# Four result buffers instead of two in a routed feed-forward kernel, and PSUM banks of their own for the last two tiles

**Profiler page.** The page is one execution under the profiler, slowest core; times in us unless marked ns, Lnnn a source line. Parts: engine busy times, 40 slices in busy tenths (PEclk is TensorE's granted clock), DMA queues, the critical chain, the costliest instruction groups (busy, mean ns, idle before and its releaser), DMA issues.

```text
span 287.6 us, 6683 instructions
## 1 busy us (share of the span) xinstructions
PE 274.6 (95%) x2019; PEld 243.4 (85%) x2019; DVE 197.0 (69%) x755; ACT 164.3 (57%) x404; POOL 134.1 (47%) x224
## 2 busy tenths in 40 slices
PE   7789999999999999999978999999999999989995
PEld 7578889898899989888766888888898889869984
DVE  1658555676877776776766867776776666655895
ACT  2247777787677666557522455666655556545530
POOL 8104876668687784445671013333334433334100
PEclk9999999999999999999989999999999999999999
DMA  7379639434334111111132323333333333371386
GB/s 232 33 184 412 210 105 266 116 90 132 113 97 127 37 40 38 40 38 59 57 112 75 76 59 112 99 107 111 96 111 110 96 114 109 99 326 57 112 292 220
DMA packets 24029, 35.38 MB, mean 123 GB/s; under 512 B 8027, under 2 KB 14811, under 8 KB 23611
## 3 DMA queue, kind: packets, MB, share of 16 engines
q1 hardware_dynamic: 17392, 24.69, 27.9%
q0 software_dynamic: 3408, 9.41, 9.2%
q10 hardware_dynamic: 3195, 0.85, 1.5%
HBM read 22.07 MB, written 12.87 MB: 121 GB/s over the span
## 4 chain that ended last, share of the span: by engine, by line
PE 84%; DMA 6%; DVE 4%; issue 1%; ACT 1%; another core or an unknown queue 1%; ACTq 0%; SPq 0%; DVEq 0%
PE psum L1128 14%; PE psum L1129 13%; PE psum L1130 13%; PE psum L1199 13%; PE psum L1134 8%; PE psum L1188 6%; PE psum L1153 6%; PE psum L1215 5%; DMA results<-probs_t,place 2%; PE psum L1182 2%; DMA rows<-in_wv 2%; PE psum L1233 2%; DMA value_rows<-hid 1%; DMA v_rows<-value_rows 1%
## 5 line engine op out<-in xcount | busy, mean ns | idle before, releaser
L501 POOL DMA_INDIRECT results<-probs_t,place x39 | 37.4, 959 | 78.8 <-ACT probs_t L602 78.8
L1199 PEld LDWEIGHTS psum<-vals,probs_t 128*128 128x128 f32 x320 | 37.9, 192 | 3.1 <-issue 2.6
L464 POOL DMA_INDIRECT lists<-rows,dest x32 | 31.9, 996 | 18.5 <-DVE dest L825 11.3
L1199 PE MATMUL psum<-vals,probs_t 128*128 128x51 f32 x320 | 39.9, 274 | 0.2 <-DVE vals L687 0.2
L473 POOL TENSOR_TENSOR w_lo<-w_stage,w_hi 128x256 fp32r<-128x256 f32 x54 | 37.7, 732 | 3.6 <-ACT w_hi L540 3.4
L1128 PE MATMUL psum<-w_lo,x_hi 128*128 (+1 forms) x82 | 35.9, 438 | 0.0
L587 ACT ACTIVATE act_s<-psum,share 128x256 f32<-128x256 f32 x39 | 18.5, 474 | 30.3 <-issue 24.9
L921 DVE TENSOR_TENSOR h_lo<-psum,h_hi 128x256 fp32r<-128x256 f32 x47 | 19.9, 424 | 20.3 <-ACT h_hi L515 20.2
L864 DVE TENSOR_REDUCE row_max<-psum 128x16 f32<-128x1232 f32 x16 | 23.0, 1440 | 14.2 <-PE psum L1130 13.0
L1129 PE MATMUL psum<-w_hi,x_lo 128*128 (+1 forms) x82 | 32.4, 396 | 0.0
L1130 PE MATMUL psum<-w_hi,x_hi 128*128 (+1 forms) x82 | 32.4, 395 | 0.0
(11 more groups left out here) (199 smaller groups left out, 708.7 us busy)
## 6 DMA issues: line engine op xcount, KB each, us to landing
w_stage<-in_ffn SPq DMA_DIRECT2D x27, 256.0 KB, 3.0
probs<-lists SPq DMA_DIRECT2D x39, 131.0 KB
w_hi<-results SPq DMA_DIRECT2D x2, 1024.0 KB, 6.4
w_hi<-results SPq DMA_DIRECT2D x8, 256.0 KB, 4.8
out_x<-resid SPq DMA_DIRECT2D x7, 256.0 KB, 2.6
lists<-pad_rows SPq DMA_DIRECT2D x1, 1048.0 KB, 7.1
resid<-in_x SPq DMA_DIRECT2D x1, 1024.0 KB, 11.2
x_t<-in_xt SPq DMA_DIRECT2D x1, 896.0 KB, 9.4
```

The lines of the kernel that those rows point to most:

```text
L464: pool.indirect_dma_start(lists, bass.IndirectOffsetOnAxis(ap=dest[:, n:n + 1], axis=0), rows[:, cols(slot, ROW)], None).then_inc(scat[slo ...
L501: pool.indirect_dma_start(results, bass.IndirectOffsetOnAxis(ap=place[:, j:j + 1], axis=0), y_rows[:, cols(par)], None).then_inc(b_out[par ...
L1199: last = mm(o_b[:, head_base(c) * HV:(head_base(c) + VHEADS) * HV], probs_t[:, cols(c, P)], vals[:, cols(batch * CHUNKS + c, VHEADS * HV)] ...
```

**Old kernel.**

- three runs, us: 287.42, 287.88, 459.03
- median, us: 287.88
- profiled execution: its time, us: 289.36
- profiled execution: its span, us: 287.6
- busy in the span: TensorE, VectorE, ScalarE, GpSimd: 95%, 69%, 57%, 47%
- granted TensorE clock, mean of the span: 0.994

**Computes.**

```
xf = layernorm(x)                                    # 2048 tokens x 256
scores = sigmoid(xf @ gate_w.T);  sel = top_k(scores + expert_bias, 2)
for each (token, chosen expert e):                   # 4096 pairs
    r = xf[token] * score
    h = silu(r @ w1[e].T) * (r @ w3[e].T)            # 256 hidden
    y = (h @ w2[e].T) * score
    out[token] += y
out += silu(xf @ sw1.T) * (xf @ sw3.T) @ sw2.T       # the shared expert, every token
x = x + out
```

**Patch.**

`y_rows` gets four buffers (`RESULT_BUFS = 4`), with four semaphores `b_out0` to `b_out3`, four dump areas and four copies of the token's number in each list row, which grows from 262 to 264 words. ScalarE's wait is now for the scatter four list tiles back. SyncE loads four counts before the lower results, and VectorE works them out with five small instructions instead of three, right after item 4. GpSimd writes four instead of two columns of places for the unused rows. Items 53 and 54 (tiles 14 and 15) get the banks `y_b` and `ht_b`, which the expert stage has finished with, in place of `o_b` and `a_b`; item 53 waits for the last expert tile to be read, item 54 for nothing of this kind.

```
-LIST_BUFS = 4
+LIST_BUFS = RESULT_BUFS = 4
+ROW = ID + RESULT_BUFS
...
-    late_y = o_b, a_b
+    late_y = (o_b, a_b) * 3
...
+    late_y += y_b, ht_b
...
-            sp.wait_ge(s["lower_step"], 3)
-            scattered_before = [sp.value_load(lower_i[0:1, par:par + 1], min_val=8 * (TOKENS // P),
-                                              max_val=16 * ((TILES_B + 1) // 2)) for par in range(2)]
+            sp.wait_ge(s["lower_step"], RESULT_BUFS + 1)
+            scattered_before = [sp.value_load(lower_i[0:1, n:n + 1], min_val=16 * (TOKENS // P // RESULT_BUFS),
+                                              max_val=16 * -(-TILES_B // RESULT_BUFS)) for n in range(RESULT_BUFS)]
             sp.wait_ge(b_out[0], scattered_before[0])
             sp.wait_ge(b_out[1], scattered_before[1])
+            sp.wait_ge(b_out[2], scattered_before[2])
+            sp.wait_ge(b_out[3], scattered_before[3])
...
-            for par in range(2):
-                sp.wait_ge(b_out[par], 16 * ((TILES_B + 1 - par) // 2))
+            for n in range(RESULT_BUFS):
+                sp.wait_ge(b_out[n], 16 * len(range(n, TILES_B, RESULT_BUFS)))
...
-            for a, extra in ((ID_EVEN, 0), (ID_ODD, P)):
-                pool.iota(pad_rows[:, a:a + 1], pattern=[[0, 1]], base=RESULTS + extra, channel_multiplier=1,
+            for n in range(RESULT_BUFS):
+                pool.iota(pad_rows[:, ID + n:ID + n + 1], pattern=[[0, 1]], base=RESULTS + n * P, channel_multiplier=1,
...
-                par = j % 2
+                buf = j % RESULT_BUFS
                 pool.wait_ge(s["b_y"], j + 1)
                 pool.indirect_dma_start(
                     results, bass.IndirectOffsetOnAxis(ap=place[:, j:j + 1], axis=0),
-                    y_rows[:, cols(par)], None).then_inc(b_out[par], 16)
+                    y_rows[:, cols(buf)], None).then_inc(b_out[buf], 16)
...
-                    need(act, b_out[j % 2], (j - j % 2) * 8)
-                    act.activation(y_rows[:, cols(j % 2)], y_b[:, 0:DIM], ACT.Copy,
+                    need(act, b_out[j % RESULT_BUFS], 16 * (j // RESULT_BUFS))
+                    act.activation(y_rows[:, cols(j % RESULT_BUFS)], y_b[:, 0:DIM], ACT.Copy,
...
-                y = y_b if t < EARLY else late_y[t % 2]
+                y = y_b if t < EARLY else late_y[t - EARLY]
...
-            ts(lower_f[:, 0:1], ends, P / 2, ROUNDING_2, ALU.add, ALU.add).then_inc(s["lower_step"], 1)
-            ts(lower_f[:, 1:2], ends, -P / 2, ROUNDING_2, ALU.add, ALU.add).then_inc(s["lower_step"], 1)
-            dve.wait_ge(s["lower_step"], 2)
-            ts(lower_i[:, :], lower_f[:, :], -ROUNDING_2, 16.0 / (2 * P), ALU.add, ALU.mult).then_inc(s["lower_step"], 1)
+            for n in range(RESULT_BUFS):
+                ts(lower_f[:, n:n + 1], ends, float(P * (RESULT_BUFS - 1 - 2 * n) // 2), ROUNDING_Y,
+                   ALU.add, ALU.add).then_inc(s["lower_step"], 1)
+            dve.wait_ge(s["lower_step"], RESULT_BUFS)
+            ts(lower_i[:, :], lower_f[:, :], -ROUNDING_Y, 16.0 / (RESULT_BUFS * P),
+               ALU.add, ALU.mult).then_inc(s["lower_step"], 1)
...
-                if half == 0 and n >= LATE + 2:
-
-                    pe.wait_ge(s["b_added"], shared_tile(n) - 1)
+                if half == 0:
+
+                    if LATE + 2 <= n < ITEMS - 2:
+                        pe.wait_ge(s["b_added"], shared_tile(n) - 1)
+                    elif n == ITEMS - 2:
+                        pe.wait_ge(s["b_y"], TILES_B)
                 a = EXPERTS * EW + KT * UP + half * DIM
-                return product(late_y[u][:, 0:DIM], [v[:, cols(u, P)] for v in late_h[(m - LATE) % 4]],
+                return product(late_y[n - LATE][:, 0:DIM], [v[:, cols(u, P)] for v in late_h[(m - LATE) % 4]],
```

More of the change, by code:

```diff
@@ L48 @@
 REGION = TOKENS + P
-EXPERT, SCORE, ID_EVEN, ID_ODD = DIM, DIM + 2, DIM + 4, DIM + 5
-ROW = DIM + 6
+EXPERT, SCORE, ID = DIM, DIM + 2, DIM + 4
 ROW_BUFS = 8
-LIST_BUFS = 4
+LIST_BUFS = RESULT_BUFS = 4
+ROW = ID + RESULT_BUFS
 RESULTS = TOPK * TOKENS
@@ L90 @@
 ROUNDING = float(P << 23)
-ROUNDING_2 = float(2 * P << 23)
+ROUNDING_Y = float(RESULT_BUFS * P << 23)
 WARM_UP = 7
@@ L179, in layer_kernel @@
     lists = nc.dram_tensor("lists", [EXPERTS * REGION + P, ROW], F32, kind="Internal").ap()
-    results = nc.dram_tensor("results", [RESULTS + 2 * P, DIM], F32, kind="Internal").ap()
+    results = nc.dram_tensor("results", [RESULTS + RESULT_BUFS * P, DIM], F32, kind="Internal").ap()
     resid = sb("resid", TILES * DIM)
@@ L257, in layer_kernel @@
     limit_p, twice_p = sb("limit_p", 1), sb("twice_p", 1)
-    lower_f, lower_i = sb("lower_f", 2), sb("lower_i", 2, I32)
+    lower_f, lower_i = sb("lower_f", RESULT_BUFS), sb("lower_i", RESULT_BUFS, I32)
     column_i, row_i = sb("column_i", 1, I32), sb("row_i", 1, I32)
@@ L283, in layer_kernel @@
     list_rows = probs[:, 0:LIST_BUFS * ROW]
-    y_rows = probs_t[:, 0:2 * DIM]
-    expert_f, twice, no_place = (probs_t[:, 2 * DIM + n * TILES_B:2 * DIM + (n + 1) * TILES_B] for n in range(3))
+    y_rows, of_tiles = probs_t[:, 0:RESULT_BUFS * DIM], probs_t[:, RESULT_BUFS * DIM:]
+    expert_f, twice, no_place = (of_tiles[:, cols(n, TILES_B)] for n in range(3))
     lower_tiles, higher_tiles = (v3(w_hi[:, cols(n, TILES * DIM)].bitcast(F32), TILES) for n in range(TOPK))
@@ L308, in layer_kernel @@
         "x2_high x2_low b_in0 b_in1 b_in2 b_in3 b_t_ps b_x_high b_x_low b_h_ps b_silu b_hid b_ht_ps b_h_high b_h_low b_y_ps "
-        "b_added b_y b_mine b_share b_meta b_out0 b_out1 lower_step lower_in0 lower_in1 lower_sum "
+        "b_added b_y b_mine b_share b_meta b_out0 b_out1 b_out2 b_out3 lower_step lower_in0 lower_in1 lower_sum "
         "c_in0 c_in1 c_in2 c_in3 c_in4 c_in5 c_in6 c_in7 c_sum c_out").split()}
     w_in, scat = [s[f"w_in{n}"] for n in range(STAGES)], [s[f"scat{n}"] for n in range(ROW_BUFS)]
-    b_in, b_out = [s[f"b_in{n}"] for n in range(LIST_BUFS)], [s["b_out0"], s["b_out1"]]
+    b_in, b_out = [s[f"b_in{n}"] for n in range(LIST_BUFS)], [s[f"b_out{n}"] for n in range(RESULT_BUFS)]
     c_in, lower_in = [s[f"c_in{n}"] for n in range(len(SUM_GROUPS))], [s["lower_in0"], s["lower_in1"]]
@@ L349, in _ @@
                 if n == PADS_WITH:
-                    sp.wait_ge(s["pads_done"], 4)
+                    sp.wait_ge(s["pads_done"], 2 + RESULT_BUFS)
                     first_rows = lists[0:EXPERTS * REGION, :].rearrange("(e r) c -> r e c", e=EXPERTS)[0:P]
@@ L436, in _ @@
                 pool.memset(pad_rows[:, a:b], value).then_inc(s["pads_done"], 1)
-            pool.iota(dump[:, :], pattern=[[0, (TILES_B + 1) // 2], [P, 2]], base=RESULTS, channel_multiplier=1,
+            pool.iota(dump[:, :], pattern=[[0, -(-TILES_B // RESULT_BUFS)], [P, RESULT_BUFS]], base=RESULTS, channel_multiplier=1,
                       allow_small_or_imprecise_dtypes=True).then_inc(s["dumps"], 1)
-            for a, extra in ((ID_EVEN, 0), (ID_ODD, P)):
-                pool.iota(pad_rows[:, a:a + 1], pattern=[[0, 1]], base=RESULTS + extra, channel_multiplier=1,
+            for n in range(RESULT_BUFS):
+                pool.iota(pad_rows[:, ID + n:ID + n + 1], pattern=[[0, 1]], base=RESULTS + n * P, channel_multiplier=1,
                           allow_small_or_imprecise_dtypes=True).then_inc(s["pads_done"], 1)
@@ L812, in placed_ids @@
                 meta = rows[:, slot * ROW:(slot + n) * ROW].rearrange("p (t c) -> p t c", t=n)
-                dve.tensor_copy(meta[:, :, ID_EVEN:ID_ODD + 1],
-                                ids[:, first:first + n].unsqueeze(2).to_broadcast([P, n, 2])).then_inc(s["place_step"], 1)
+                dve.tensor_copy(meta[:, :, ID:ROW],
+                                ids[:, first:first + n].unsqueeze(2).to_broadcast([P, n, RESULT_BUFS])).then_inc(s["place_step"], 1)
             def placed_rows(g):
@@ L967, in my_share @@
                     ALU.mult, ALU.mult).then_inc(s["b_share"], 1)
-                a += (ID_EVEN, ID_ODD)[j % 2]
+                a += ID + j % RESULT_BUFS
                 stt(place[:, j:j + 1], list_rows[:, a:a + 1], no_place[:, j:j + 1], is_mine[:, 1:2],
@@ L1382, in late_results @@
                 t = shared_tile(n)
-                mm(late_y[t % 2][:, 0:DIM], ident[:, :], tiles[:, t, :], start=False, stop=False, skip_group_check=True)
+                mm(late_y[n - LATE][:, 0:DIM], ident[:, :], tiles[:, t, :], start=False, stop=False, skip_group_check=True)
             def step_b(n):
```

**Outcome.** Change in run time: -0.8%.

The changed kernel takes 285.3 us against 287.4 of the kernel before in the runs made side by side (one of 459.03 us left out), a ratio of 0.992 with a 95% interval of 0.990 to 0.995. The forecast was 285.6. A second comparison in more rounds gave 0.990 (0.983 to 0.996).

The account below looks back on a forecast made before the run. TensorE held 84% of the chain, so gains lay in its idle time at the scatter collision and the end. -1.5 (A) + 0.1 (counts) - 0.9 (B) = -2.3 took 287.88 to 285.6 us; own range 285.0 to 286.2.

Parts of the forecast that it names:

- Part A: Expert stage: four places for results remove ScalarE's waits for the scatters of j = 31 and 32, gaining 1.5 us.
- SyncE's two more counts: Before the lower transfers: two more loads and waits delay them 0 to 1.24 us, costed at nothing.
- VectorE's two small instructions: Just ahead of `h_low` of item 5: two more count instructions add 0.1 us to TensorE.
- Two more words in a row: Scatters, list loads and fills: 0.8% more bytes, between 0 and 0.1 us, taken as 0.
- Part B: End of the kernel: own banks for the last two tiles move the additions 1.1 us earlier, gaining 0.9 us.
- The outputs: Last two tiles' transfers: issued 1.0 us earlier; gain 0.4 to 1.0 us depending on landing time, 0.9 taken.
- part A nothing: Rival, expert stage: the collision costs timed runs little or another wait replaces it; 287.1 us, chance 0.11.
- Part B nothing: Rival, kernel end: bunched outputs or the last higher transfer set the end; 286.5 us, chance 0.13.
- The second fall of the clock: Rival, just behind the routing stage: TensorE's clock falls again; 287.3 us, two stretches 289.0 (chance 0.04).

Follow-up runs that it names:

- part B alone: The kernel before, with two places for results, but banks of their own for the last two tiles: 287.1 us against 287.9 for the kernel before.
- part A alone: The changed kernel, four places for results kept, last two tiles taking turns with the two late banks again: 285.7 us against 287.9 for the kernel before.

**Why the prediction was right, and where it wasn't.**

The time and the mechanism hold: 2.1 to 2.5 us measured, 2.3 forecast. By its steps:

Part A, 1.5 us of loss read at TensorE's rounds: the same stretch shows 1.4 in the traces. Four places cover scatters of 7.1 us, as worked out from 10.16 us; three would leave a wait of 0.6. In the runs part A is worth 1.7 to 2.2. The term was a little small. It came from one execution, and the traces with two places show the collision at 1.4 to 2.7 us; which of this the timed runs pay isn't shown. A scatter that meets an `instruction` packet is also covered by four places and not always by two (a wait of 0.56 us without the lower transfers, one of 0.25 at j = 9 in the profile before); the prediction took the scatters outside the collision all at 2.4 us.

SyncE's two more counts: bounded at 1.24 us, and they took 1.5. The bound came from the idle time after the last list load, and the second pair was dearer than that; why isn't shown. Being hidden it cost nothing, as argued; but it moved the transfers against the scatters, and with that start a single wait of 3.25 us came when the wait was put back.

VectorE's two small instructions, taken at 0.1 us: `h_low` of item 5 runs from 157.66 to 158.08 in the changed kernel, and TensorE uses it at 158.49 without a wait, 0.41 us later. They cost nothing there.

Two more words in a row, taken at 0: in the traces they change a wait by 1.3 us, and in the runs the sum is between 0.1 us of gain and 0.2 of loss. The step's sum was right and its reasoning too simple: it counted bytes, and looked for no wait on the first list load, because the profile before had none. There TensorE came to it only at 159.09, behind the lower clock, which probably hid it.

Part B: the additions were to come 1.1 us earlier, and came 1.14 earlier, with VectorE late next as forecast. The outputs are the step that was mis-sized. I took 0.9 of the 1.0 us by the row of 2.0 us; they took 2.5, and 0.5 was left in the traces, at the low side of the 0.4 to 1.0 (0.8 in the runs of part B alone, 0.3 between part A alone and both). The rule of the Trainium skill ("DMA: Bandwidth & Descriptors", "Queues, rings and completion order"), that a semaphore's increment lands behind all earlier writes of that DMA engine, gave just these two ends, and the landings agree with it: 1.9 us without the pair, 2.5 behind it, 3.2 with the outputs closer together. They would also agree with DMA engines that are simply shared, and no run tells the two apart. I should have taken the lower end.

The two errors, part A too small and part B too large, are of opposite sign, so that their sum came out within 0.3 us is partly luck. The rivals: "part A nothing" is refuted by part A alone. "Part B nothing" is refuted by the traces (0.5 us in its stretch) and by part B alone (0.8 us in 8 against 11 runs that overlap in part); on top of part A the runs can't tell 0.3 us from nothing. The second fall of the clock didn't come: in the changed kernel's profile the granted clock is 1.00 up to the last matmul.

**What to carry to other kernels.**

Where a buffer's release is a DMA, its round trip must be taken from the worst stretch and not from the median: two places were ample for 2.4 us and failed in the one stretch where 2 MB shared the DMA engines, and three engines stood behind that one wait. Deeper buffering leaves the collision alone and removes who waits for it. That was worth more here (2.2 us) than removing the transfers (1.2 to 1.4), and without them a wait was left in the trace, for a scatter that was slow for another reason; four places cover that one too. At the end of a kernel count the landing, not the issue: work that ends 1.1 us earlier, behind outputs that are still under way, gave 0.5.

**What the runs showed that I had not expected.**

Up to j = 31 rounds take 2.542 to 2.547 us where list rows have 262 words and 2.548 to 2.557 where they have 264 to 272 (mean of 31 rounds in each trace), a difference too small and too uneven to be called an effect of the row length. A scatter took 4.7 us while the DMA engines had a share of about 0.2, with one 16 KB `instruction` packet beside it. And GpSimd, idle and with an addition of 1.49 us to do, made the kernel 1.3 us slower when it took 0.6 us off VectorE.
